# Attention on one core: the two rounds of narrow value matmuls of a group stand back to back

### Which function is being tuned?

```
n = h * w                                   # 4096
q, k, v = jnp.split(qkv, 3, axis=1)         # each (b, 4, 32, n)
scores = jnp.einsum('bhdn,bhdm->bhnm', q, k) * scale
attn = jax.nn.softmax(scores, axis=-1)
out = jnp.einsum('bhnm,bhdm->bhdn', attn, v)
```

### What does the change do?

Only `step_order` changes. In the regular steps R0 and R1 (R2 and R3, and so on) stand together in the first step of three behind one maximum, where they stood in the first and in the second step; R8, R9 and R10 stand together in the last step, with no maxima between them. The counts of maxima in the steps change from 3, 2, 2 to 2, 3, 2 (last four steps: 3, 2, 0, 3 to 2, 3, 1, 2). No operation is added, dropped or resized, and the ring keeps its three banks.

```diff
-    counts = {"R": (3, 2, 2), "first": (1, 1, 1), "last": (3, 2, 0, 3)}
+    counts = {"R": (2, 3, 2), "first": (1, 1, 1), "last": (2, 3, 1, 2)}
...
     if u == UNITS - 1:
-        return [maxima[0], "R8", maxima[1], "R9", maxima[2], "R10"]
-    if u < 3 or u % 3 == 2:
+        return [maxima[0], "R8", "R9", "R10"] + maxima[1:]
+    if u < 3 or u % 3:
         return maxima
-    before = 2 if n == 3 else 1
-    return maxima[:before] + [f"R{2 * (u // 3 - 1) + u % 3}"] + maxima[before:]
+    r = 2 * (u // 3 - 1)
+    return [maxima[0], f"R{r}", f"R{r + 1}"] + maxima[1:]
```

### What does the profiler show before the change?

How to read it: one execution, slowest core, us unless ns; L and a number is a source line. 1 busy time by engine, 2 the same in 40 slices (tenths; PEclk the granted TensorE clock), 3 DMA queues, 4 the chain that set the end, 5 groups by cost and what they waited for, 6 DMA issues and landing times. The chain is left out here.

```text
span 6996.1 us, 113305 instructions
## 1 busy us (share of the span) xinstructions
PE 6308.6 (90%) x32336; PEld 2528.0 (36%) x32336; DVE 4756.5 (68%) x6624; ACT 3504.2 (50%) x4086; POOL 4504.1 (64%) x2185
## 2 busy tenths in 40 slices
PE   8999997888899999788889999978889999997887
PEld 2222222656222222265622222226553222222655
DVE  6777772775777777277577777727757777763765
ACT  4555554433555555443355555544335555564343
POOL 2888883655288888365528888836552888883655
PEclk8999998998899999899889999989988999998998
DMA  0000000000000000000000000000000000000000
GB/s 27 0 0 0 0 0 1 1 0 1 25 0 0 0 0 0 1 1 0 1 25 0 0 0 0 0 1 1 0 1 25 0 0 0 0 0 1 1 0 12
DMA packets 7125, 21.94 MB, mean 3 GB/s; under 512 B 2592, under 2 KB 2720, under 8 KB 6816
## 3 DMA queue, kind: packets, MB, share of 16 engines
q1 hardware_dynamic: 6944, 19.62, 0.8%
HBM read 10.96 MB, written 8.39 MB: 3 GB/s over the span
## 5 line engine op out<-in xcount | busy, mean ns | idle before, releaser
L1019 DVE TENSOR_REDUCE arena<-ps 128x1 f32<-128x512 f32 x4096 | 2656.4, 688 | 822.6 <-PE ps L396 794.6
L804 ACT ACTIVATE arena<-ps 128x1024 f32<-128x1024 f32 x2048 | 2044.9, 1024 | 1275.3 <-PE ps L406 1269.3
L1248 POOL TENSOR_TENSOR arena<-arena 128x1024 f32<-128x1024 f32 x640 | 1507.6, 2356 | 563.5 <-PE ps L424 354.9
L1252 POOL TENSOR_TENSOR arena<-arena 128x1024 f32<-128x1024 f32 x640 | 1508.9, 2358 | 98.0 <-ACT arena L804 57.2
L396 PE MATMUL ps<-arena 96*128 (+1 forms) x4096 | 1495.0, 396 | 30.4 <-DVE arena L1019 25.5
L421 PE MATMUL ps<-arena 128*32 128x512 f32 x8192 | 1492.7, 607 | 21.4 <-POOL arena L1252 20.4
L424 PE MATMUL ps<-arena,cst 128*32 128x512 f32 x2816 | 1475.0, 607 | 0.0
L406 PE MATMUL ps<-arena 98*128 (+1 forms) x4096 | 1218.7, 384 | 124.4 <-ACT arena L804 124.4
L1292 POOL TENSOR_TENSOR arena<-arena 128x1024 f32<-128x1024 f32 x448 | 845.6, 1914 | 570.0 <-DVE ps L1142 554.2
L396 PEld LDWEIGHTS ps<-arena 96*128 (+1 forms) x4096 | 396.4, 97 | 1550.6 <-DVE arena L1019 989.6
L897 ACT ACTIVATE ps<-ps 128x1024 f32<-128x1024 f32 x448 | 431.2, 1006 | 1015.8 <-PE ps L602 1015.8
(11 more groups left out here) (113 smaller groups left out, 5107.3 us busy)
## 6 DMA issues: line engine op xcount, KB each, us to landing
x<-x_in SPq DMA_DIRECT2D x16, 512.0 KB, 7.7
out<-arena SPq DMA_DIRECT2D x16, 512.0 KB, 6.9
arena<-arena SPq DMA_DIRECT2D x256, 1.0 KB
cst<-consts_in SPq DMA_DIRECT2D x1, 2320.5 KB, 9.0
arena<-raw_in SPq DMA_DIRECT2D x1, 192.0 KB, 9.0
```

The lines of the kernel that those rows point to most:

```text
L804: nc.scalar.activation(p32[:, u % NB, :], src, ACT.Exp, scale=SCALE).then_inc(s_p32, 1)
L1019: nc.vector.tensor_reduce(mx[:, m:m + 1], ps[:, bank, :], AX.X, ALU.max).then_inc(s_red, 1)
L1248: nc.gpsimd.tensor_tensor(acc[:, g % 2, :], p32[:, u % NB, :], p32[:, (u + 1) % NB, :], ALU.add).then_inc(s_pair, 1)
L1252: nc.gpsimd.tensor_tensor(acc[:, g % 2, :], acc[:, g % 2, :], p32[:, (u + 2) % NB, :], ALU.add).then_inc(s_acc, 1)
```

### How long did it take before?

| what | value |
|---|---|
| time, median of 3 | 6997.55 us (6991.65 to 6998.28) |
| profiled execution, its own time | 6997.88 us |
| its span in the trace | 6996.1 us |
| mean granted clock of TensorE | 0.938 of full speed |
| PE busy (matmuls) | 6308.6 us, 90% |
| DVE busy | 4756.5 us, 68% |
| POOL busy | 4504.1 us, 64% |
| ACT busy | 3504.2 us, 50% |
| L1019, DVE reduce of the maxima, x4096 | 2656.4 us, 688 ns each; idle before them 822.6 us, 794.6 of it for PE L396 |
| L396, PE `max_tile`, x4096 | 1495.0 us, 396 ns each |
| L406, PE `scores`, x4096 | 1218.7 us, 384 ns each |
| L421 and L424, PE `pv_round`, x8192 and x2816 | 1492.7 and 1475.0 us, 607 ns each |

### What did the forecast say?

The prediction took TensorE and VectorE to bound the kernel in turns through the three-bank ring. Losses less gains gave 0.73 us a tile, 88 us over 120 tiles, less about 5 us on the others: 7080 us, range 7010 to 7130 us.

### Did it help?

The edit cost 0.64% of the run time.

The changed kernel takes 7042.74 us (median of four, 7037.12 to 7045.18) against 6997.91 us before (median of four too): ratio 1.0064, 95% interval 1.0047 to 1.0082. It is slower by 45 us; the forecast was 7080 us with a range of 7010 to 7130 us. The time of the profiled execution is 7043.26 us, and the mean granted clock is 0.938, as before.

The account below looks back on a forecast made before the run.

Parts of the forecast that it names:

- the seventh maximum: Plain cycle: last maximum between double rounds, held until the fourth is reduced, 3.13 us after the rounds; cycle 5.32 us.
- the spread of sums: Cycle R2 to R4: this matmul itself waits until 3.13 us, delaying what follows; cycle 6.79 us against 6.15 us.
- the projection: Cycle R4 to R6: this matmul itself waits until 3.13 us, delaying what follows; cycle 6.71 us against 6.06 us.
- joining two rounds: Between rounds and wide matmuls: each join saves about 0.2 us of switches, six joins a tile.
- the three cycles R0 to R2: R0 to R2, R2 to R4, R4 to R6: waiting for reductions adds 0.21, 0.64 and 0.65 us a tile.
- 0.64 us between reductions: On VectorE: successive reductions come 0.64 us apart, the first starting 0.43 us after its matmul.
- the tile's end: Last step of a tile: three rounds together gain 0.55 us.
- from there to R0: From R10 to R0: one maximum now fills the wait for the exponential, gaining 0.22 us.
- a difference of large terms: Whole tile: 0.21 + 0.64 + 0.65 - 0.55 - 0.22 = 0.73 us slower.
- The way to the other side: Whole tile: reductions keep up, the ring never holds TensorE, joins save 1.2 us; about 6850 us. Chance of faster 0.12.

### Why the time came out as it did

The main cause of the 45 us is VectorE's pace behind the ring of three PSUM banks, each of which holds a maximum until VectorE has reduced it. Between two double rounds stand seven maxima, the first of them written when VectorE has already emptied the ring. The fourth reduction ends at 0.43 + 0.69 + 3 x 0.61 = 2.95 us after the rounds, and what needs its bank (the seventh maximum, the spread of sums or the projection) cannot start earlier; the spread was seen to start at 3.02 us. With VectorE reading half the columns of each maximum, the same order is 155 us faster than the order of before (6732.27 against 6887.6 us, one time each); with whole reductions it is 45 us slower. No run varied the number of banks, so that a fourth bank would help as well is argued and not shown.

The change is two effects of opposite sign, and each was measured alone. Joining R8, R9 and R10 and leaving the rest saves 87 us (6908.22 us), as a tile's end has maxima to spare that fit into a wait for the exponential. Joining the rounds of the regular steps and leaving the end costs 155 us (7150.51 us). The sum, 68 us slower, is more than 45 us. By stretches the two parts add up everywhere but from the end of R10 to R0. There the parts give 0.12 us more and 0.22 us less, and the changed kernel has the whole 0.22 us less; over 120 tiles that is 14 of the 23 us between the sums.

Point by point:

- That joining two rounds saves a switch from narrow rounds to wide matmuls and one back, at about 0.1 us each: right. Sets of a round start 0.43 us apart, the first wide matmul 0.54 us after the last set, and the first round 0.31 us after a maximum that otherwise takes 0.22 us. The Trainium skill, TensorEngine Tiling (Array Packing), section Key Properties, says that changing the tiling mode drains the engine; the traces don't show the drain itself, but a price of 0.1 us each way at these switches, which agrees with it. With half reductions the joined order saved 1.35 us a tile, where six joins at 0.2 us make 1.2 us.
- That the three cycles R0 to R2 (the plain one), R2 to R4 and R4 to R6 would stretch, because the ring holds the seventh maximum, the spread of sums and the projection: right in mechanism and sign. The spread and the projection both started 3.02 us after the double round, 0.05 us after the fourth reduction was done. For the plain cycle the forecast had the ring hold the seventh maximum. In the trace it held the fourth for about 0.18 us and the sixth for about 0.30 us, and the seventh came 3.09 us after the rounds, behind a pair of scores and after its bank was free. With half reductions that cycle took 4.78 us, and these two holds are the 0.47 us to 5.25 us. The Trainium skill, TensorEngine Tiling (Array Packing), section PSUM Bottleneck, says that tiling speeds up TensorE and not the evacuation of PSUM, which may then become the bottleneck. No run here varies the tiling; the limit by evacuation is of the same kind, as TensorE finishes its rounds earlier and waits for reductions.
- Their size was the term that went wrong: forecast 5.32, 6.79 and 6.71 us, measured 5.25, 6.66 and 6.58 us. I took 0.64 us between reductions, from a row of the old order of seven in 4.49 us. That row gives (4.49 - 0.69) / 6 = 0.63 us, and two of its reductions stand 0.69 and 0.65 us apart because they wait for their maxima. With a full ring it is 0.60 us, or 0.61 us on average over a row of seven. So the spread and the projection started at 3.02 us and not at the forecast 3.13 us (whose terms add up to 3.12), the seventh maximum at 3.09 us, and each double round took 1.85 us where I had 1.88. The three cycles came out 0.33 us shorter than forecast, of the 0.36 us by which the forecast of 0.73 us a tile exceeded the measured 0.37 us.
- That the tile's end would gain: right, R6 to the end of R10 took 7.43 us (forecast 7.45, before 8.00), and from there to R0 4.43 us (forecast 4.43, before 4.65).
- That the sum is a difference of large terms: three stretches cost 1.17 us a tile (forecast 1.50) and two give back 0.79 us (forecast 0.77). So an error of at most 2% in each of the three cycles halved the net loss, and the time fell into the range with half of the forecast slowdown.
- The way to the other side, that the reductions keep up and 1.2 us a tile are saved, did not happen with whole reductions. It is what the kernels with half reductions showed, at 1.35 us.
- What the prediction left out: joined rounds also make scores wait for an exponential between R6 and R8. The trace shows 0.27 us of it with the regular steps changed alone, 0.14 us with the changed order and half reductions, and about 0.05 us in the changed kernel, where the ring has already delayed those scores. No run changes this wait alone. GpSimd's idle time before its first addition rose from 563.5 to 813.9 us over the run, but TensorE's idle time for GpSimd before the rounds did not (20.4 us before, 18.7 us changed).

### What carries over to other kernels?

When two engines share a short ring, the order of the producer decides how its output is spread in time, not only what it costs. Long work that doesn't use the ring serves as cover for the consumer: where many items of the ring are due, keep it in pieces between them (joining it there cost 155 us here), and join it where few are due (that saved 87 us). Measure the consumer's pace where it has a backlog, and price each stretch between two landmarks by itself; a change that joins many places may be a gain in one kind of them and a loss in the others.

### What did the runs show of the hardware that was not expected?

A reduction of 128x512 from PSUM shows 0.69 us alone. In a backlog the starts stand 0.60 us apart. The average of 0.61 us over a row of six or seven has one gap of 0.65 us in it, in which the second reduction waits for its maximum. Of 128x256 it shows 0.42 us alone and 0.33 us from start to start, in the opening of an image at the full clock. Half the columns thus save 0.27 us of 0.60.

TensorE's granted clock fell to 0.50, its lower level of 1.2 GHz, in the opening of an image, where it made one maximum for each reduction and nothing else. The same 10 us in the kernel before and in the one of the same order with half reductions; the columns are the stretch, its length, busy time and instructions of PE, PEld, DVE, ACT and POOL, the granted clock, the DMA share and GB/s:

```profile
110.00:120.00 10.00, 10.00 (x18) 1.77 (x17) 10.00 (x18) 0.00 (x0) 0.00 (x0) 0.50 0.00 0
```

```profile
110.00:120.00 10.00, 8.57 (x25) 2.33 (x24) 9.24 (x28) 0.00 (x0) 0.00 (x0) 0.83 0.00 1
```

PE shows as busy throughout in the first, with 18 matmuls: a busy TensorE can be one at its lower clock. VectorE sets the pace there: the reductions stand 0.60 us apart, as in the tiles at the full clock, so the low clock costs these maxima nothing. It does cost where TensorE sets the pace. With half reductions the clock was 0.50 from 114 to 116 us, and the maxima and reductions of that stretch stand 0.43 us apart instead of 0.33 us. In the kernel before, the clock stayed at 0.50 until after 148 us, and the scores behind the opening start 0.43 us apart instead of 0.22 us. In the tiles the clock was at its full level, 1.00 from 300 to 900 us.
